# Quantised attention: the fp32 sums of exponentials gathered into one block every four steps

**Profile.** How to read it: one execution, slowest core, us unless ns; L and a number is a source line. 1 busy time by engine, 2 the same in 40 slices (tenths; PEclk the granted TensorE clock), 3 DMA queues, 4 the chain that set the end, 5 groups by cost and what they waited for, 6 DMA issues and landing times. The chain is left out here.

```text
span 6779.6 us, 98646 instructions
## 1 busy us (share of the span) xinstructions
PE 6004.3 (89%) x27490; PEld 2187.8 (32%) x27490; DVE 4171.8 (62%) x11082; ACT 3605.6 (53%) x4948; POOL 966.4 (14%) x886
## 2 busy tenths in 40 slices
PE   8888687869775999999999999999999996999999
PEld 3444233323331222222222222222222222444444
DVE  5666534224474888888888888888888883212211
ACT  1000003201112999999989999899999993110110
POOL 4333100001242011111111011111111010000000
PEclk9999799989895999999999999999999998999999
DMA  2222210142231111011111111011111102000000
GB/s 71 65 65 65 86 52 17 51 140 63 67 84 26 23 25 23 20 24 28 27 19 22 26 24 23 20 24 27 27 19 24 25 16 98 25 19 31 21 10 13
DMA packets 327983, 260.27 MB, mean 38 GB/s; under 512 B 224502, under 2 KB 241174, under 8 KB 327336
## 3 DMA queue, kind: packets, MB, share of 16 engines
q1 hardware_dynamic: 327464, 254.19, 15.2%
HBM read 159.12 MB, written 52.02 MB: 31 GB/s over the span
## 5 line engine op out<-in xcount | busy, mean ns | idle before, releaser
L2015 ACT ACTIVATE x_expd<-x_ps_s,x_k_step_h 128x1024 f32<-128x1024 f32 x2048 | 2282.2, 1116 | 24.1 <-PE x_ps_s L1955 13.0
L2083 DVE TENSOR_SCALAR x_levels<-x_expd 128x1024 bf16<-128x1024 f32 x2048 | 1519.1, 743 | 40.8 <-ACT x_expd L2015 32.1
L2071 DVE CUSTOM_DVE_ANT_0 x_larger<-x_ps_side,x_gaps 128x512 bf16<-128x512 f32 x2048 | 1413.9, 690 | 83.1 <-PE x_ps_side L1936 44.7
L2024 ACT ACTIVATE x_gaps<-x_ps_side 128x512 f32<-128x512 f32 x2048 | 1220.0, 596 | 249.5 <-PE x_ps_side L1924 235.6
L1955 PE MATMUL x_ps_s<-x_q_aug,x_k_aug 102*128 102x512 bf16 x4096 | 1096.2, 388 | 54.5 <-ACT x_expd L2015 53.3
L1973 PE MATMUL x_ps_d<-x_expd,x_ones 128*32 128x512 f32 x8208 | 1088.7, 608 | 0.0
L1936 PE MATMUL x_ps_side<-x_k_peak,x_q_peak 96*128 96x512 bf16 x2048 | 830.1, 405 | 117.3 <-DVE x_part_peak L2071 112.3
L1924 PE MATMUL x_ps_side<-x_k_peak,x_q_peak 96*128 96x512 bf16 x2048 | 813.9, 397 | 91.5 <-issue 72.6
L282 PE MATMUL a_ps_y<-a_kv,a_g 128*128 128x512 f32 x1280 | 607.8, 633 | 79.6 <-DVE a_prod L381 79.6
L1936 PEld LDWEIGHTS x_ps_side<-x_k_peak,x_q_peak 96*128 96x128 bf16 x2048 | 198.4, 97 | 1373.0 <-DVE x_part_peak L2071 1301.4
L1955 PEld LDWEIGHTS x_ps_s<-x_q_aug,x_k_aug 102*128 102x128 bf16 x4096 | 394.6, 99 | 605.2 <-ACT x_expd L2015 284.3
(11 more groups left out here) (297 smaller groups left out, 5269.5 us busy)
## 6 DMA issues: line engine op xcount, KB each, us to landing
a_x<-in_x SPq DMA_DIRECT2D x64, 256.0 KB, 3.4
x_q_peak<-qT SPq DMA_DIRECT2D x32, 384.0 KB
x_k_aug<-kT SPq DMA_DIRECT2D x32, 384.0 KB
x_exp_sum<-inverses SPq DMA_DIRECT2D x33, 256.0 KB
a_c<-in_ctx SPq DMA_DIRECT2D x32, 256.0 KB, 3.7
a_graw<-kernel_padded SPq DMA_DIRECT2D x32, 256.0 KB, 3.9
base<-a_x SPq DMA_DIRECT2D x32, 256.0 KB, 2.9
hidden<-a_hid SPq DMA_DIRECT2D x32, 256.0 KB, 2.9
```

The costliest lines, as they stand in the source:

```text
L2015: act.activation(expd[n % RING][:], ps_s[n % 2][:], ACT.Exp, bias=LN_P_LEVELS, scale=k_step_h[:, kt:kt + 1]).then_inc(exp_ready, 1)
L2024: act.activation(gaps[g % 2][:], ps_side[0][:], ACT.Abs).then_inc(gap_used, 1)
L2071: dve.tensor_tensor_reduce(larger[:], ps_side[1][:], gaps[g % 2][:], 0.5, LOWEST, ALU.add, ALU.max, part_peak[:, tile, pair:pair + 1]).the ...
L2083: dve.tensor_scalar(levels[n % LEVEL_RING][:], expd[n % RING][:], ROUNDER, ROUNDER, ALU.add, ALU.subtract).then_inc(rounded, 1)
```

**Timings so far.**

| what | value |
|---|---|
| median of 3 runs | 6792.36 us |
| profiled execution, its own time | 6781.3 us |
| its span | 6779.6 us |
| TensorE busy | 6004.3 us (89%) |
| VectorE busy | 4171.8 us (62%) |
| ScalarE busy | 3605.6 us (53%) |
| exponentials (L2015), 2048 | 2282.2 us, 1116 ns each |
| Abs of the gap (L2024), 2048 | 1220.0 us, 596 ns each |
| rounding (L2083), 2048 | 1519.1 us, 743 ns each |
| maximum (L2071), 2048 | 1413.9 us, 690 ns each |
| fp32 sums (L1973), 8208 records | 1088.7 us, 608 ns each |
| level matmuls (L1969), 4104 | 415.7 us, 395 ns each |

**Computes.**

```python
q = _fq_sym(q, axis=-1)
k = _fq_sym(k, axis=-1)
v = _fq_sym(v, axis=2)
attn = jnp.einsum('bhqd,bhkd->bhqk', q, k)
attn = jax.nn.softmax(attn.astype(jnp.float32), axis=-1)
attn = _fq_unsigned(attn, axis=-1)      # rounds to 255 levels of the row's largest
out = jnp.einsum('bhqk,bhkd->bhqd', attn, v)
```

**Patch.**

`weigh` is split in two. The level matmuls of a pair stay where they were. The fp32 matmuls of the exponentials, with the count `weighed` behind them, are left out at each even pair and done for two pairs in a row at the odd one. The last two pairs of the last head are done one by one.

```diff
-                def weigh(pair):
+                def weigh_levels(pair):
 
                     n = pair * PAIRED
                     s, kt = n // STEPS_PER_PASS, n % STEPS_PER_PASS // 2
...
                         pe.matmul(ps_o[at, :], v_h[:, kt, :], levels[(n + j // 2) % LEVEL_RING][:, cols], start=(kt == 0),
                                   stop=(kt == TILES - 1))
+
+                def add_exponentials(pair):
+
+                    n = pair * PAIRED
+                    kt = n % STEPS_PER_PASS // 2
                     for j in range(4):
                         at, cols = slice(j * Q_DIM, (j + 1) * Q_DIM), slice(j % 2 * CHUNK, (j % 2 + 1) * CHUNK)
                         m = pe.matmul(ps_d[at, :], ones[:], expd[(n + j // 2) % RING][:, cols], start=(kt == 0),
...
                     if this_head:
-                        weigh((n - WEIGH_LAG) // PAIRED)
+                        pair = (n - WEIGH_LAG) // PAIRED
+                        weigh_levels(pair)
+                        if pair % 2:
+                            add_exponentials(pair - 1)
+                            add_exponentials(pair)
                     total_of_pair(n + 1)
                     gap(n + 2)
                 if not next_head:
                     for pair in range((STEPS - WEIGH_LAG) // PAIRED, STEPS // PAIRED):
-                        weigh(pair)
+                        weigh_levels(pair)
+                        add_exponentials(pair)
```

**After the run.** Run time went up by 5.5%.

The kernel took 7161.53 us, the median of 4 runs (7158.81 to 7165.56), against 6790.98 us before in the same comparison: 1.0549 of it, 95% interval 1.053 to 1.0567, or 371 us more. Nearly the whole difference lies in the attention stage. The trace gives the first and the last score matmul; before they start at 2208.5 and 5628.8 us, after at 2218.2 and 6005.0 us, so the stage grew from 3420.3 to 3786.8 us, by 366.5 us, 0.716 us for each of 512 double pairs; the whole span grew by 379.1 us, from 6779.6 to 7158.7.

The account below looks back on a forecast made before the run. It took the steady attention loop of TensorE, VectorE and ScalarE, 3.05 us a pair, as the bound. 512 x 0.85 x 0.65 us is 283 us lost: 6792 + 283 = 7075 us, 8 times in 10 between 6940 and 7180.

Parts of the forecast that it names:

- The fp32 block delays ScalarE's operands, and the gap matmul comes just in time: Steady attention loop, 3.05 us a pair: the fp32 block's 0.96 us lies on it; Abs starts 0.04 us after the gap matmul.
- The light pair keeps only about 0.4 us: Pair without a block: its sum matmul waits for the previous step's maximum, so comes only about 0.4 us earlier.
- The loss comes because the gap matmul is late and the Abs stands first: Heavy pair: gap matmul some 0.96 us later, less 0.1 to 0.4 won; ScalarE idles, losing 0.55 to 0.75 per two pairs.
- The ring of eight tiles for the exponentials, freed later, adds no wait: Attention loop: no added wait, since a pair's exponentials come after that block in TensorE's order anyway.
- The sum: Attention stage: 512 double pairs x 0.85 in the steady loop x 0.65 us is 283 us, added to 6792.
- The way to a faster kernel: TensorE hides the double block, a third of ScalarE's 235.6 us behind the gap matmul goes: about 6710 us; faster: 0.11.

**Why the prediction was right in direction and low by 87 us.**

**The cause.** The change puts two blocks of fp32 matmuls for the sums of exponentials, 1.82 us of TensorE's queue, between one batch of ScalarE's operands and the next, in one pair of steps out of two (the heavy pair). The pair without a block (the light one) cannot bank what it is given. So ScalarE and TensorE, which the steady pairs had kept busy throughout, each wait for the other once in two pairs: 3.12 us at whose end TensorE waits for ScalarE's exponential, then 3.72 us at whose end ScalarE waits for TensorE. Two pairs last 6.83 us in place of 6.10, and 512 x 0.73 = 374 us, against 371 us measured. The length of the heavy pair's block shows it. With a block and a half against half a block, 1.39 us in the heavy pair, two pairs lasted 6.40 us; with the change's 1.82 us, 6.83 us: 0.43 us more of block, 0.43 us more of time. With 0.96 us in the heavy pair and none in the light one (half of the sums left out) they lasted 5.97 us, again 5.01 us plus the block; but that is also about ScalarE's own pace, so this point alone would not show it.

**The fp32 block delays ScalarE's operands, and the gap matmul comes just in time: right.** The forecast read that off the 0.04 us between the end of the gap matmul behind the block and the start of ScalarE's Abs, its reader. With the double block that Abs waited 0.73 us once in two pairs, and ScalarE's idle time behind the gap matmul rose from 235.6 to 578.9 us on the page.

**The light pair keeps only about 0.4 us: right.** The forecast said that the sum matmul, which stands ahead of the gap matmul, could start only that much earlier in the pair without a block, as it waits for VectorE's maximum of the step before. After, the second sum matmul of that pair starts 1.33 us behind the first (3001.64 to 3002.97) and waits there for the maximum. Before, a steady pair took 1.72 us from the first to the second:

```profile
2999.97 0.39 PE L1936 MATMUL x_ps_side<-x_k_peak,x_q_peak 96*128 96x512 bf16 x1
...
3001.69 0.39 PE L1936 MATMUL x_ps_side<-x_k_peak,x_q_peak 96*128 96x512 bf16 x1
...
3002.45 0.21 PEld L1955 LDWEIGHTS x_ps_s<-x_q_aug,x_k_aug 102*128 102x128 bf16 x2 [0.22 <-ACT x_expd L2015]
```

Most of that 0.39 us is then lost to the wait for ScalarE: the idle time ahead of the weights of the next scores is 0.62 us, against 0.22 in the last of these rows. Leaving out every second block altogether gained 59 us of the 492 us that these blocks hold TensorE's queue.

**The loss comes because the gap matmul is late and the Abs stands first: too narrow.** With the second block moved behind the sum and gap matmuls the Abs was not held up, yet the kernel took 7237.34 us: the exponential waited 1.00 us for its scores. What ScalarE needs next from behind the second block is late, whichever operand it is.

**The ring of eight tiles for the exponentials, freed later, adds no wait: right.** With one block in every pair, but each counted a pair late, a pair lasted 3.07 us against 3.05, and the kernel took 6852.76 us, 65 us more, against 371 us more with the change.

**The sum: low in two terms.** The forecast took 512 x 0.85 x 0.65 us = 283 us. The loss of a double pair was 0.73 us, inside the stated 0.55 to 0.75 but not its middle. That range does not follow from its own terms: 0.96 us later, less 0.1 to 0.4 us won, is 0.56 to 0.86 us. Measured, the double block is 0.86 us longer than a single one (1.82 less 0.96), and 0.13 us of it was won back. The larger miss is the share. The forecast let 0.85 of the double pairs lose time, without a row for that number, and the rest, at the turns of heads, nothing. The stage grew by 366.5 us, which is 0.98 of 512 x 0.73. Timed from every fourth exponential to the next in both traces, 401 of 511 double pairs lost 0.6 to 0.9 us, 300 us in all, and the other 110 lost 67 us between them: the turns of heads hid next to nothing.

**The way to a faster kernel** was that TensorE would run far enough ahead and that fp32 and bf16 would alternate half as often. Grouping does save something: two blocks in a row take 1.82 us, two single ones 2 x 0.96 = 1.92 us, and 0.10 us x 512 is 51 us of TensorE's queue. It is already in the 6.83 us, and does not pay for the wait. The Trainium skill, Perfetto Trace Analysis, section Matmul Optimizations, says that the matmul engine's power follows its use and that matmuls should therefore run back to back in batches. In the steady stretch this case had nothing to win from it: the granted clock was 1.00 before and after.

The same page of the Trainium skill, section Optimization Strategy, reads one and the same gap that comes again and again on an engine that should be saturated as a possible sign of too few buffers. The 0.73 us ahead of one Abs in four is such a gap, and there is one bank each for the sum and the gap. Whether more banks would let TensorE run ahead wasn't tried.

**What to carry to other kernels.**

When two engines feed each other through one or two buffers, a block of work is priced by its length between two handovers, not by its total. The same work in larger lumps can cost almost all of the lump's excess (0.73 of 0.86 us here), as the light turn beside it has nowhere to put what it wins. Before work is grouped ahead of an operand, read how close its consumer starts behind it (0.04 us here), and multiply the loss by the number of turns, not by the share of time that the steady ones fill. Moving the lump behind that operand only helps if nothing else that is needed soon stands behind it.

**What was not expected of the hardware.**

Two blocks of fp32 matmuls in a row held TensorE's queue for 1.82 us, 0.10 us less than two single blocks of 0.96 us with bf16 matmuls ahead and behind. Splitting a block by columns cost next to nothing: a block and a half took 1.39 us, and 1.82 x 0.75 is 1.37 us.

What is saved seems to go with the shape of the matmuls rather than with fp32. Before, the bf16 level matmuls, which have the same 128x32 weights as the fp32 ones, held the queue for 0.23 us ahead of the block (3000.50 to 3000.73), and the block for 0.96 us ahead of the sum matmul, whose weights are 96x128. With the block put ahead of the level matmuls, it took 0.88 us (3001.64 to 3002.52) and they 0.33 us (3002.52 to 3002.85): whichever stood just ahead of the sum matmul took about 0.1 us longer. What causes it was not tested. The level matmuls of the kernel before in its timeline:

```profile
3000.50 0.40 PE L1969 MATMUL x_ps_o<-x_levels,x_v_h 128*32 128x512 bf16 x4
```
